# A retention layer on eight cores: new orders of work, constants made on chip, smaller rotation tables

## The chip, the cores and the metric

The kernel runs on all 8 cores of one Trainium2 chip. Each core computes one sequence of 1024 tokens by itself; nothing passes between cores. The metric is the device time in microseconds (us) of the slowest core. The engines are called by their profile names beside their own: PE is TensorE (PEld its weight loads), DVE is VectorE, ACT is ScalarE, POOL is GpSimd, SP is SyncE, which here only issues DMAs.

## The reference, cut to what matters

```python
h = concat(token_table[ids], category_table[ids])          # 1024 x 256 per core
x = layernorm(h)
Q, K = xpos(x @ W_Q), xpos(x @ W_K, downscale=True)        # 8 heads of 32, rotated pairs with a decay
V = x @ W_V
Y = ((Q @ K^T) * D) @ V                                    # D causal, a power of gamma per head
Yn = (Y - mean) / sqrt(var + eps) * gn_weight + gn_bias    # mean and variance over each head's 32
h = h + (silu(x @ W_G) * Yn) @ W_O
y = layernorm(h)
q_lhs, q_rhs = int8 values of y (a scale per row) and of rhs (a scale per column)
h = h + (q_lhs @ q_rhs) * lhs_scale * rhs_scale
```

## The kernel before

The 1024 tokens are 8 tiles of 128. Every engine runs a list of steps that is written out by hand in `ORDER` (lines 49 to 109), each step being a function with a tile number. The order of an engine is strict; engines wait for each other by semaphores inside the steps.

**Loading.** SP issues the loads (L325 to L350): the token ids, two thirds of W_Q, W_K, W_V (`w_sb`, 256 KB each; parts 0 and 1 are Q and K, part 2 is V), the identity, the rotation tables `rot_sb` in groups of tiles (`TABLES`; per token 256 cosines and 512 sines, the sines once with a minus sign and once without), the third part of the weights, W_G, the causal mask, `head_mean` (a block matrix of 1/32), and later the rest. POOL issues one indirect DMA a tile (`gather`, L372), which fetches 128 rows of 1 KB of `h0`.

**Steps of a tile.** DVE takes statistics (`stats1` L475, `aggregate1` L479). ACT computes the reciprocal deviation with a logarithm and an exponential for a group of tiles (`log_var1` L894, `rstd1` L899; groups (0), (1, 2), (3, 4), (5, 6, 7)), DVE the shift (`shift1` L485), ACT the normalised tile (`normalise1` L904; for tile 0 DVE, L491). PE transposes it (`transpose_x` L683). The transposed tile is kept as a high part in fp32r (`split_high`, ACT L909) and a rest (`split_low`, DVE L496), and the weights too (`high_weights` ACT L875 and L878, `split_weights` DVE L451, `split_gate` POOL L378, and `centre_v`, DVE L441 and L443, which takes each head's mean out of W_V ahead of them). A product is then high x high, high x low and low x high: `project_qk` (L698, the first two) and `project_qk_rest` (L703, the third), `project_v` (L713), `gate_product` (L724, L728; tiles in pairs, two halves). `rotate` on DVE (L506, L507) makes the cosine and the sine product out of PSUM, `add_rotated` on POOL (L385) adds them, PE transposes the sum (`transpose_qk` L736), ACT copies it (`copy_qk`). `scores`, the masking (half by ACT and POOL, `copy_scores` and `mask_scores` L390, half by DVE, `copy_masked` L514), `update` (the state of the tile, L746), `add_state`, `recall` and `retain` (Y from the state and from the scores), `square_y`, `variance` (L800), `log_variance`, `y_rstd`, `scale_y`, `gate_y`, `output` (L810), `residual`, the row maximum, `quantise`, `transpose_q`, `ffn`, `dequantise`, `add_result` and `store` follow. `warm_up` (L844) is a product of zeros on PE that nobody reads.

**Banks.** The projection of Q and K of a tile fills one PSUM bank of 128 x 512. By `QK_BANK` it is `bank_qk`, or that of Y for tiles 1 and 3. The projection after it into the same bank waits until DVE has rotated the tile in it:

```python
                after(rotated, qk_tile[bank] + 1)
                qk_tile[bank] = t
```

## Time and profile before

| | us |
|---|---|
| median of the 3 runs | 85.25 |
| lowest and highest run | 84.86, 87.32 |
| the profiled execution, whole time | 84.94 |
| its span from first to last instruction, slowest core (core 1) | 82.9 |
| spans of the eight cores | 80.8 to 82.9 |
| busy: PE, PEld | 70.8 (85%), 56.7 |
| busy: DVE, ACT, POOL | 54.7 (66%), 49.2, 35.1 |

The span is what the trace covers; the profiled execution took 2.04 us more than it. In the profile a line such as L683 is a line of the kernel before. Busy PE time is not PE at its peak, since matmuls overlap and their ends are modelled.

### The profile page before, as it was taken

What the parts mean: (1) busy time and instruction counts of PE and PEld (TensorE: products, weight loads), DVE (VectorE), ACT (ScalarE), POOL (GpSimd) and SP (SyncE); (2) the same over time, 40 slices, a digit from 0 to 9 for tenths busy, and PEclk for the clock granted to TensorE, in tenths of its full rate; (3) what the DMA queues carried; (4) which work ended last, traced back from release to release, by engine and by line L of the source; (5) the groups of instructions that cost most, each with busy time, mean ns of one, the idle gap of its engine ahead of it and who ended that gap; (6) DMA issues with size and microseconds to landing.
All of it is one profiled execution on the core that took longest, in us unless ns stands there. A gap on an engine that the chain in (4) does not pass through costs nothing.

```text
span 82.9 us, 2167 instructions; the slowest of 8 cores (80.8 to 82.9 us)
## 1 busy us (share of the span) xinstructions
PE 70.8 (85%) x812; PEld 56.7 (68%) x812; DVE 54.7 (66%) x155; ACT 49.2 (59%) x133; POOL 35.1 (42%) x42
## 2 busy tenths in 40 slices
PE   4998181999699999999999999999999998896510
PEld 4997151886489999987877686867776767665200
DVE  1000915999956878976466062977897689889990
ACT  6023212636899656458846467575679598998700
POOL 0187785055160706604734030314349562526730
PEclk9999999999999999999999999999999999999995
DMA  0698897987707950000000000000000000011333
GB/s 2 86 229 138 166 283 209 339 130 291 242 7 196 362 209 4 0 8 0 0 4 8 0 0 0 8 0 0 8 0 8 0 0 0 0 63 67 126 136 118
DMA packets 4217, 7.14 MB, mean 86 GB/s; under 512 B 752, under 2 KB 3184, under 8 KB 4080
## 3 DMA queue, kind: packets, MB, share of 16 engines
q1 hardware_dynamic: 3824, 5.97, 25.0%
q0 software_dynamic: 384, 1.05, 5.3%
q8 instruction: 6, 0.10, 0.4%
q14 instruction: 3, 0.02, 0.1%
HBM read 5.97 MB, written 1.05 MB: 85 GB/s over the span
## 4 chain that ended last, share of the span: by engine, by line
PE 60%; DMA 11%; DVE 11%; ACT 6%; issue 5%; POOL 3%; DVEq 0%
PE bank_o L810 9%; DMA h<-in_table,ids_sb 8%; PE bank_s L713 7%; PE bank_s L758 6%; PE bank_y L782 5%; PE bank_y L770 5%; PE bank_qk L698 5%; PE bank_s L724 5%; PE bank_qkt L736 4%; PE bank_s L800 4%; DMA ids_sb<-in_ids 3%; PE bank_qk L703 3%; POOL h L372 3%; PE bank_s L728 2%; PE bank_o L746 2%
## 5 line engine op out<-in xcount | busy, mean ns | idle before, releaser
L385 POOL TENSOR_TENSOR qk_rot<-rot_cos,rot_sin 128x512 f32<-128x512 f32 x8 | 10.3, 1282 | 14.6 <-DVE rot_sin L507 14.6
L390 POOL TENSOR_SCALAR_AFFINE_SELECT sT<-sT 128x512 f32<-128x512 f32 x8 | 5.1, 634 | 16.0 <-ACT sT L923 16.0
L372 POOL DMA_INDIRECT h<-in_table,ids_sb x8 | 8.2, 1020 | 5.1 <-DMA ids_sb<-in_ids 3.3
L844 PE MATMUL bank_qkt<-zeros 128*128 128x128 f32 x52 | 8.9, 340 | 1.1 <-DVE zeros L622 1.1
L475 DVE BATCH_NORM_STATS2 stats_sb<-h 128x6 f32<-128x256 f32 x8 | 3.2, 415 | 9.4 <-DMA h<-in_table,ids_sb 9.4
L844 PEld LDWEIGHTS bank_qkt<-zeros 128*128 128x128 f32 x52 | 8.6, 252 | 1.2 <-DVE zeros L622 1.1
L514 DVE TENSOR_TENSOR sT<-bank_s,causal 128x512 f32<-128x512 f32 x8 | 5.5, 689 | 5.3 <-PE bank_s L758 5.1
L810 PE MATMUL bank_o<-wo_sb,zT 128*128 128x257 f32 x32 | 8.8, 396 | 0.1
L810 PEld LDWEIGHTS bank_o<-wo_sb,zT 128*128 128x128 f32 x32 | 5.5, 190 | 1.7 <-DVE h2c L577 0.7
L416 POOL TENSOR_TENSOR res<-deq,h 128x256 f32<-128x256 f32 x6 | 4.3, 732 | 5.3 <-DVE deq L614 5.3
L923 ACT COPY sT<-bank_s 128x512 f32<-128x512 f32 x8 | 4.7, 586 | 2.4 <-PE bank_s L758 2.4
L703 PE MATMUL bank_qk<-w_hi,xT_lo 128*128 128x512 f32 x12 | 4.2, 432 | 2.1 <-issue 2.1
L401 POOL TENSOR_SCALAR h<-h2c 128x256 f32<-128x256 f32 x6 | 5.5, 920 | 1.1 <-DVE h2c L577 1.1
L758 PE MATMUL bank_s<-qkT 32*128 32x128 f32 x128 | 5.8, 296 | 0.0
L683 PE MATMUL bank_s<-ident,xhat 128*128 128x128 f32 x16 | 3.2, 283 | 2.8 <-DVE xhat L491 2.0
L758 PEld LDWEIGHTS bank_s<-qkT 32*128 32x128 f32 x128 | 4.3, 185 | 1.7 <-issue 1.7
L928 ACT ACTIVATE gates<-bank_s 128x256 f32<-128x256 f32 x8 | 3.1, 383 | 3.7 <-PE bank_s L728 3.7
L496 DVE TENSOR_TENSOR xT_lo<-bank_s,xT_hi 128x256 fp32r<-128x256 f32 x8 | 3.3, 417 | 2.9 <-ACT xT_hi L909 2.9
L782 PE MATMUL bank_y<-sT,v_sb 128*32 128x128 f32 x128 | 5.1, 276 | 0.0
L913 ACT COPY v_sb<-bank_s 128x256 f32<-128x256 f32 x8 | 3.0, 369 | 3.5 <-PE bank_s L713 3.5
L918 ACT COPY qkT<-bank_qkt 128x512 f32<-128x512 f32 x8 | 4.7, 588 | 0.5 <-PE bank_qkt L736 0.5
L736 PE MATMUL bank_qkt<-ident,qk_rot 128*128 128x128 f32 x32 | 4.9, 276 | 0.0
(107 smaller groups left out, 186.4 us busy)
## 6 DMA issues: line engine op xcount, KB each, us to landing
rot_sb<-in_rot_t SPq DMA_DIRECT2D x1, 1536.0 KB, 9.0
out<-res SPq DMA_DIRECT2D x8, 128.0 KB, 1.8
w_sb<-in_w_qkv SPq DMA_DIRECT2D x3, 256.0 KB, 4.3
rot_sb<-in_rot_t SPq DMA_DIRECT2D x2, 384.0 KB
rot_sb<-in_rot_t SPq DMA_DIRECT2D x1, 768.0 KB, 6.3
wg_sb<-in_w_g SPq DMA_DIRECT2D x1, 256.0 KB, 4.4
wo_sb<-in_w_o SPq DMA_DIRECT2D x1, 256.0 KB, 4.9
rhs_sb<-in_rhs SPq DMA_DIRECT2D x1, 256.0 KB, 4.9
```

The costliest lines, as they stand in the source:

```text
L372: pool.indirect_dma_start(h0[:, t, 0:D], None, table, bass.IndirectOffsetOnAxis(ap=ids_sb[:, t:t + 1], axis=0))\
L385: nc.gpsimd.tensor_tensor(qk_rot[:, t % QK_RING, :], rot_cos[:, t % RING, :], rot_sin[:, t % RING, :], ALU.add).then_inc(rot_added, 1)
L390: nc.gpsimd.affine_select(out=sT[:, t % RING, 0:2, :, :], in_=sT[:, t % RING, 0:2, :, :], compare_op=ALU.is_ge, fill=0.0, base=0, pattern= ...
L401: nc.gpsimd.tensor_scalar(h2[:, t, :], h2c[:, t, 0:D], h2c[:, t, D:], None, ALU.add)\
L514: nc.vector.tensor_tensor(sT[:, t % RING, 2:4, :, :], ps_s[:, 2:4, :].rearrange("p h (g n) -> p h g n", n=P), causal[:, :].unsqueeze(1).un ...
L703: ins = pe.matmul(qk_bank(t), xT_lo[:, t, k, :], w_hi[:, k, QK_CUT], start=False, stop=(k == KC - 1))
L713: ins = pe.matmul(ps_v, x[:, t, k, :], w[:, k, V_CUT], start=(n + k == 0), stop=(n == 2 and k == KC - 1))
L736: ins = pe.transpose(bank_qkt[:, m, :], qk_rot[:, t % QK_RING, m * P:m * P + P], ident[:, :])
L758: ins = pe.matmul(ps_s[:, h, g * P:g * P + P], qkT[rows, t % QK_RING, HG + g, :], qkT[rows, t % QK_RING, g, :], start=True, stop=True)
L782: ins = pe.matmul(ps_y(t)[rows, g * P:g * P + P], v_sb[:, t, g * P + h * HD:g * P + h * HD + HD], sT[:, t % RING, h, g, :], start=t + g == ...
L810: ins = pe.matmul(ps_out, zT[:, t % RING, k, :], wo_sb[:, k, :], start=(k == 0), stop=(k == KC - 1))
L844: pe.matmul(bank_qkt[:, 0, :], zeros[:, :], zeros[:, :], start=True, stop=True)
```

## The change

- **Constants.** The identity and the causal mask are made by POOL ahead of its gathers (a fill and an `affine_select` each), `head_mean` by DVE (a fill, four small fills and a copy into `head_mean_r`). Their three loads of 64 KB are gone. PE waits for the identity by `constants`, no longer by `loaded_ident`.
- **Sines.** The table has each sine once, without a sign: 512 values a token where there were 768. `rotate` reads the sines with the same broadcast as the cosines. `add_rotated` is two POOL instructions of 256 columns, a subtraction for one half of each pair and an addition for the other.
- **Loads.** SP no longer waits for the second part of the weights before it issues the third, nor for the third before W_G. The tables come in five groups, and the last does not wait for `rotated`.
- **Banks.** Tile 2 is projected into the output's bank, tile 4 (and no longer 3) into Y's.
- **First product.** `project_qk` waits for the low parts of the weights only ahead of its second half.
- **Orders.** The lists of all four computing engines are new. In the list of DVE `split_weights 1` stands behind `aggregate1 1`, `rotate 0` behind `shift1 2`; in that of ACT `high_weights 3` stands behind `normalise1 3`; PE transposes tile 0 of Q and K much later and has one warm-up less ahead of its list.
- **Kept.** `SPLIT_SQUARES` is empty, so the variance is still one fp32 product; the steps for a split one are defined and not issued, and `head_mean_r` is read by nobody. `GATHERS_FIRST` is above the last tile in both kernels (8 and 99), so it does nothing.

```diff
-WARM_UP = 14
+WARM_UP = 13
-TABLES = ((0, 1), (1, 2), (2, 4), (4, 8))
+TABLES = ((0, 1), (1, 2), (2, 4), (4, 6), (6, 8))
-QK_BANK = {1: "y", 3: "y"}
+QK_BANK = {1: "y", 2: "o", 4: "y"}
+SPLIT_SQUARES = ()
...
     "tensor": """
-        warm_up 0  warm_up 1  warm_up 2  warm_up 3  warm_up 4  transpose_x 0  warm_up 5  warm_up 6  warm_up 7
-        project_qk 0  project_qk_rest 0  warm_up 100  warm_up 101  transpose_x 1  warm_up 102  warm_up 103
-        project_qk 1  transpose_x 2  project_qk_rest 1  transpose_qk 0  project_qk 2  project_qk_rest 2  project_v 0
-        transpose_x 3  gate_product 0  update 0  project_v 1  project_qk 3  transpose_x 4  gate_product 1
-        transpose_qk 1  project_qk_rest 3  transpose_x 5  gate_product 2  project_v 2  transpose_x 6  gate_product 3
...
+        warm_up 0  warm_up 1  warm_up 2  warm_up 3  transpose_x 0  warm_up 4  warm_up 5  warm_up 6  warm_up 100
+        project_qk 0  warm_up 101  warm_up 102  warm_up 103  warm_up 104  transpose_x 1  project_qk_rest 0
+        project_qk 1  transpose_x 2  project_qk_rest 1  project_v 0  project_qk 2  project_qk_rest 2  transpose_x 3
+        project_v 1  project_qk 3  project_v 2  transpose_x 4  gate_product 0  project_qk 4  transpose_qk 0
+        project_qk_rest 3  gate_product 1  transpose_qk 1  transpose_x 5  project_qk_rest 4  gate_product 2
+        project_qk 5  transpose_x 6  gate_product 3  project_qk_rest 5  transpose_qk 2  gate_product 4
+        transpose_x 7  project_v 3  gate_product 5  project_qk 6  scores 0  update 0  project_qk_rest 6
+        transpose_qk 3  gate_product 6  project_v 4  gate_product 7  transpose_qk 4  update 1  retain 0  scores 1
+        project_qk 7  variance 0  project_qk_rest 7  recall 1  scores 2  update 2  retain 1  transpose_qk 5
+        project_v 5  variance 1  recall 2  retain 2  update 3  scores 3  update 4  transpose_qk 6  recall 3
...
     "vector": """
-        stats1 0  aggregate1 0  split_weights 0  normalise1 0  split_weights 1  stats1 1  stats1 2  aggregate1 1
-        aggregate1 2  split_low 0  shift1 1  stats1 3  rotate 0  split_low 1  centre_v 0  aggregate1 3  stats1 4
-        split_low 2  aggregate1 4  split_weights 2  shift1 2  stats1 5  stats1 6  stats1 7  aggregate1 5
-        aggregate1 6  aggregate1 7  rotate 1  shift1 3  split_low 3  split_low 4  rotate 2  split_low 5  centre_o 0
...
+        stats1 0  aggregate1 0  split_weights 0  normalise1 0  stats1 1  aggregate1 1  split_weights 1  stats1 2
+        aggregate1 2  split_low 0  shift1 1  centre_v 0  split_low 1  stats1 3  split_weights 2  stats1 4
+        aggregate1 3  aggregate1 4  stats1 5  split_low 2  shift1 2  aggregate1 5  rotate 0  stats1 6  stats1 7
+        split_low 3  aggregate1 6  aggregate1 7  rotate 1  rotate 2  shift1 3  split_low 4  rotate 3  split_low 5
+        rotate 4  centre_o 0  split_low 6  rotate 5  split_low 7  copy_masked 0  add_state 0  rotate 6
+        quantise_rhs 0  add_state 1  copy_masked 1  rotate 7  add_state 2  copy_masked 2  scale_y 0  gate_y 0
...
     "scalar": """
         high_weights 0  high_weights 1  log_var1 0  rstd1 0  split_high 0  log_var1 1  rstd1 1  normalise1 1
-        split_high 1  normalise1 2  split_high 2  high_weights 2  high_weights 3  log_var1 2  rstd1 2  normalise1 3
-        normalise1 4  copy_v 0  log_var1 3  split_high 3  rstd1 3  load_silu 0  gate 0  copy_qk 0  split_high 4
-        normalise1 5  gate 1  normalise1 6  copy_v 1  split_high 5  gate 2  normalise1 7  gate 3  split_high 6
...
+        normalise1 2  split_high 1  high_weights 2  split_high 2  log_var1 2  rstd1 2  copy_v 0  normalise1 3
+        high_weights 3  split_high 3  normalise1 4  copy_v 1  log_var1 3  rstd1 3  split_high 4  load_silu 0  gate 0
+        copy_qk 0  normalise1 5  gate 1  split_high 5  normalise1 6  copy_v 2  copy_qk 1  gate 2  split_high 6
+        normalise1 7  gate 3  gate 4  split_high 7  copy_v 3  gate 5  copy_qk 2  copy_scores 0  gate 6  copy_qk 3
...
     "gpsimd": """
-        gather 0  gather 1  gather 2  gather 3  gather 4  gather 5  gather 6  gather 7  add_rotated 0  split_gate 0
-        add_rotated 1  add_rotated 2  double_means 0  add_rotated 3  add_rotated 4  mask_scores 0  add_rotated 5
-        mask_scores 1  add_rotated 6  mask_scores 2  mask_scores 3  mask_scores 4  add_rotated 7  mask_scores 5
-        mask_scores 6  add_mean 0  add_mean 1  add_mean 2  mask_scores 7  add_mean 3  add_mean 4  add_result 0
-        add_mean 5  add_result 1  add_result 2  add_result 3  add_result 4  add_result 5""",
+        gather 0  gather 1  gather 2  gather 3  gather 4  gather 5  gather 6  gather 7  split_gate 0  add_rotated 0
+        double_means 0  add_rotated 1  add_rotated 2  add_rotated 3  mask_scores 0  add_rotated 4  mask_scores 1
+        add_rotated 5  mask_scores 2  add_rotated 6  mask_scores 3  add_rotated 7  add_mean 0  mask_scores 4
+        mask_scores 5  mask_scores 6  mask_scores 7  add_mean 1  add_mean 2  add_mean 3  add_mean 4  add_result 0
+        add_result 1  add_mean 5  add_result 2  add_result 3  add_result 4  add_result 5""",
...
             sp.dma_start(ids_sb[:, :], ids).then_inc(loaded_ids, 16)
-            for k in range(2):
+
+            def load_w(k):
                 sp.dma_start(w_sb[:, :, W_CUTS[k]], w_qkv[:, :, W_CUTS[k]]).then_inc(loaded_w[k], 16)
-            sp.dma_start(ident[:, :], ident_d).then_inc(loaded_ident, 16)
 
             def load_rot(k):
                 a, b = TABLES[k]
                 sp.dma_start(rot_sb[:, a:b, :], rot_t[:, a:b, :]).then_inc(loaded_rot[k], 16)
 
+            load_w(0)
+            load_w(1)
             sp.wait_ge(loaded_w[0], 16)
             load_rot(0)
-            sp.wait_ge(loaded_w[1], 16)
-            sp.dma_start(w_sb[:, :, W_CUTS[2]], w_qkv[:, :, W_CUTS[2]]).then_inc(loaded_w[2], 16)
+            load_w(2)
             sp.wait_ge(loaded_rot[0], 16)
             load_rot(1)
-            sp.wait_ge(loaded_w[2], 16)
             sp.dma_start(wg_sb[:, :, :], w_g).then_inc(loaded_g, 16)
-            for dst, src in ((causal[:, :], causal_d), (head_mean[:, :], mean_d), (gn_sb[:, :], gn)):
-                sp.dma_start(dst, src).then_inc(loaded_late, 16)
+            sp.dma_start(gn_sb[:, :], gn).then_inc(loaded_late, 16)
             sp.wait_ge(gathered[5], 16)
             load_rot(2)
-            sp.wait_ge(gathered[7], 16)
+            sp.wait_ge(gathered[6], 16)
+            load_rot(3)
             sp.dma_start(wo_sb[:, :, 0:D], w_o).then_inc(loaded_o, 16)
             sp.dma_start(rhs_sb[:, :, :], rhs).then_inc(loaded_rhs, 16)
-            sp.wait_ge(rotated, 2)
-            load_rot(3)
+            load_rot(4)
...
+            def split_pairs(x):
+                return x.rearrange("p (h s e) -> p h s e", s=2, e=HD // 2)
...
-                nc.gpsimd.tensor_tensor(qk_rot[:, t % QK_RING, :], rot_cos[:, t % RING, :], rot_sin[:, t % RING, :],
-                                        ALU.add).then_inc(rot_added, 1)
+                for s, op in enumerate((ALU.subtract, ALU.add)):
+                    ins = nc.gpsimd.tensor_tensor(split_pairs(qk_rot[:, t % QK_RING, :])[:, :, s, :],
+                                                  split_pairs(rot_cos[:, t % RING, :])[:, :, s, :],
+                                                  split_pairs(rot_sin[:, t % RING, :])[:, :, s, :], op)
+                ins.then_inc(rot_added, 1)
...
+            def constant(n, made, fill, compare):
+                nc.gpsimd.memset(made[:, :], 1.0 - fill).then_inc(constants, 1)
+                pool.wait_ge(constants, n + 1)
+                nc.gpsimd.affine_select(out=made[:, :], in_=made[:, :], compare_op=compare, fill=fill, base=0,
+                                        pattern=[[1, P]], channel_multiplier=-1).then_inc(constants, 1)
+
+            constant(0, ident, 1.0, ALU.not_equal)
+            constant(2, causal, 0.0, ALU.is_ge)
...
-                cos = rot_sb[:, t, 0:D].rearrange("p (h e) -> p h e", e=HD // 2).unsqueeze(2)\
-                    .to_broadcast([P, 2 * HEADS, 2, HD // 2])
+                cos, sin = (rot_sb[:, t, k * D:k * D + D].rearrange("p (h e) -> p h e", e=HD // 2).unsqueeze(2)
+                            .to_broadcast([P, 2 * HEADS, 2, HD // 2]) for k in range(2))
                 qk = qk_bank(t)
                 nc.vector.tensor_tensor(pairs(rot_cos[:, t % RING, :]), pairs(qk), cos, ALU.mult)
                 nc.vector.tensor_tensor(pairs(rot_sin[:, t % RING, :]), pairs(qk)[:, :, ::-1, :],
-                                        pairs(rot_sb[:, t, D:]), ALU.mult).then_inc(rotated, 1)
+                                        sin, ALU.mult).then_inc(rotated, 1)
 
...
+            nc.vector.memset(head_mean[:, :], 0.0).then_inc(mean_made, 1)
+            dve.wait_ge(mean_made, 1)
+            for h in range(HPG):
+                rows = slice(h * HD, h * HD + HD)
+                nc.vector.memset(head_mean[rows, rows], 1.0 / HD).then_inc(mean_made, 1)
+            dve.wait_ge(mean_made, 1 + HPG)
+            nc.vector.tensor_copy(head_mean_r[:, :], head_mean[:, :]).then_inc(mean_made, 1)
...
             def project_qk(t):
-                after(low_w, 2)
+                after(high_w, 2)
...
                 for n, w in enumerate((w_hi, w_lo)):
+                    if n:
+                        after(low_w, 2)
                     for k in range(KC):
...
-            pe.wait_ge(loaded_ident, 16)
+            pe.wait_ge(constants, 2)
...
+                if t in SPLIT_SQUARES:
+                    pe.wait_ge(y2_low, among(SPLIT_SQUARES, t))
+                    pe.matmul(ps_var, head_mean_r[:, :], y2_hi[:, t % RING, :], start=True, stop=False)
+                    pe.matmul(ps_var, head_mean_r[:, :], y2_lo[:, t % RING, :], start=False, stop=True).then_inc(var_done, 1)
+                    return
...
-    cos_t = np.empty((SEQ, 2, HEADS, half))
-    sin_t = np.empty((SEQ, 2, HEADS, 2, half))
+    both = np.empty((SEQ, 2, 2, HEADS, half))
...
-        sin_t[:, m, :, 0, :] = -sin_t[:, m, :, 1, :]
...
+        both[:, 0, m] = amp * np.cos(ang)[:, None, :]
+        both[:, 1, m] = amp * np.sin(ang)[:, None, :]
...
-        "ident": np.eye(P, dtype=np.float32),
-        "head_mean": np.kron(np.eye(HPG), np.full((HD, HD), 1.0 / HD)).astype(np.float32),
-        "causal": np.triu(np.ones((P, P), np.float32)),
```

## Rows read from the trace of the kernel before

**Rows 1.** The page's busy tenths, core 1, 40 slices of 2.07 us

```profile
PE   4998181999699999999999999999999998896510
DVE  1000915999956878976466062977897689889990
```

**Rows 2.** Span of each core and its mean granted clock

```profile
core 0: 80.8 us, clock 0.983
...
core 1: 82.9 us, clock 0.989
```

**Rows 3.** Timeline of PE, cores 0 and 1, transposition of tile 3 (start, us)

```profile
19.74 0.44 PE L683 MATMUL bank_s<-ident,xhat 128*128 128x128 f32 x2 [0.73 <-ACT xhat L904]
...
21.78 0.44 PE L683 MATMUL bank_s<-ident,xhat 128*128 128x128 f32 x2 [0.82 <-ACT xhat L904]
```

**Rows 4.** The chain that ended last, in order of time, core 1 (start, us)

```profile
6.42 6.85 DMA h<-in_table,ids_sb
...
21.13 0.61 ACT xhat L904
```

**Rows 5.** Timeline of DVE, core 1, 9 to 21 us

```profile
9.87 0.68 DVE L451 TENSOR_TENSOR w_lo<-w_sb,w_hi 128x512 fp32r<-128x512 f32 x1
...
12.23 0.43 DVE L475 BATCH_NORM_STATS2 stats_sb<-h 128x6 f32<-128x256 f32 x1 [1.68 <-DMA h<-in_table,ids_sb]
...
13.29 0.43 DVE L475 BATCH_NORM_STATS2 stats_sb<-h 128x6 f32<-128x256 f32 x1 [0.63 <-DMA h<-in_table,ids_sb]
...
15.13 0.69 DVE L506 TENSOR_TENSOR rot_cos<-bank_qk,rot_sb 128x512 f32<-128x512 f32 x1
...
15.74 0.68 DVE L507 TENSOR_TENSOR rot_sin<-bank_qk,rot_sb 128x512 f32<-128x512 f32 x1
...
16.67 0.68 DVE L441 TENSOR_REDUCE wv_mean<-w_sb 128x16 f32<-128x512 f32 x1
...
20.06 1.03 DVE L485 SCALAR_TENSOR_TENSOR shift_sb<-mv,rstd_sb 128x2 f32<-128x2 f32 x1
```

**Rows 6.** Groups of instructions by line, DVE (busy us, mean ns)

```profile
L496 DVE TENSOR_TENSOR xT_lo<-bank_s,xT_hi 128x256 fp32r<-128x256 f32 x8 | 3.3, 417 | 2.9 <-ACT xT_hi L909 2.9
...
L479 DVE BATCH_NORM_AGGREGATE mv<-stats_sb 128x2 f32<-128x6 f32 x8 | 1.1, 167 | 0.1
```

**Rows 7.** Timeline of ACT, core 1, the weights' high parts

```profile
18.45 0.62 ACT L875 CAST w_hi<-w_sb 128x512 fp32r<-128x512 f32 x1 [0.34 <-DVE w_sb L443]
18.98 0.61 ACT L878 CAST wg_hi<-wg_sb 128x512 fp32r<-128x512 f32 x1
```

**Rows 8.** Timeline of POOL, core 1

```profile
3.77 1.17 POOL L372 DMA_INDIRECT h<-in_table,ids_sb  x1 [3.26 <-DMA ids_sb<-in_ids]
...
16.51 1.28 POOL L385 TENSOR_TENSOR qk_rot<-rot_cos,rot_sin 128x512 f32<-128x512 f32 x1 [2.70 <-DVE rot_sin L507]
19.67 1.40 POOL L378 TENSOR_TENSOR wg_lo<-wg_sb,wg_hi 128x512 fp32r<-128x512 f32 x1 [1.88 <-ACT wg_hi L878]
...
38.55 0.63 POOL L390 TENSOR_SCALAR_AFFINE_SELECT sT<-sT 128x512 f32<-128x512 f32 x1 [3.36 <-ACT sT L923]
...
74.56 1.44 POOL L416 TENSOR_TENSOR res<-deq,h 128x256 f32<-128x256 f32 x2 [1.52 <-DVE deq L614]
```

**Rows 9.** The page's DMA queue of SP, and core 1's window of 5 us

```profile
q1 hardware_dynamic: 3824, 5.97, 25.0%
...
5.00:10.00 5.00, 2.98 (x22) 2.79 (x21) 1.67 (x5) 1.73 (x4) 3.79 (x4) 1.00 0.95 169
```

**Rows 10.** The chain that ended last, PE's steps (start, us)

```profile
24.10 0.93 PE bank_y L698 x4
...
25.96 0.44 PE bank_qkt L736 x4
...
27.79 0.71 PE bank_s L713 x6
```

**Rows 11.** Core 6, window of 2 us; the number behind POOL's is the clock

```profile
12.00:14.00 2.00, 2.00 (x7) 1.61 (x6) 0.76 (x4) 1.01 (x3) 0.76 (x1) 0.50 0.94 301
```

101 lines of the change are left out of this document (52 added, 49 removed).

## The prediction

> **What bounds the kernel now.** I first read the page's busy tenths [rows 1]. PE is at 9 in nearly every slice from the tenth to the thirty-fourth and has holes only ahead of that: up to about 21 us it waits for others, from then to about 70 us it is the limit, and in the last six slices DVE is the full one while PE empties. So three stretches have three limits, and an edit is worth something only where it moves the limit of its own stretch.
>
> Then I asked how far the end hangs on the first stretch. The cores run the same program and differ in when their gathers land. Core 0 spans 80.8 us and core 1 82.9 [rows 2]. The last hole of PE ends at the transposition of tile 3, at 19.74 us on core 0 and 21.78 on core 1 [rows 3]. From there to the end it is 80.8 - 19.74 = 61.06 and 82.9 - 21.78 = 61.12 us: two cores that are 2.04 us apart at this point are 2.1 apart at the end. That is the ruler of this prediction. What comes ahead of tile 3's transposition moves the end one for one, and what comes behind it is as long on a late core as on an early one.
>
> What sets the 21.78? The chain of waits shows the gathers up to 13.27 us and, shortly ahead of PE, the normalising of tile 3 by ACT at 21.13 [rows 4]. Between them lies DVE. It waits for tile 1's gather until 12.23 and for tile 2's until 13.29 and has no hole of note afterwards [rows 5]: 13.29 to 21.09 us is DVE working through its list, with the shift that releases ACT standing last. Two things in it aren't needed by tile 3. One is the rotation of tile 0, 15.13 to 16.42. The other is a shift of two columns a partition that took 1.03 us, where an aggregate of hardly more takes 0.17 [rows 6]. POOL's subtraction for W_G ran from 19.67 to 21.07 [rows 8] and the shift, begun at 20.06, ended with it. I read the difference, 0.86, as DVE held off by POOL.
>
> A rule of the Trainium skill (SBUF — State Buffer, section Who interferes with whom) says that VectorE and GpSimd share a pair of ports as an exclusive lock, and that a VectorE instruction with two SBUF inputs contends with a GpSimd one that reads SBUF. The trace agrees with the 1.03 us. It speaks against one edit as well: the rotation's sum becomes two POOL instructions, and more of DVE's small SBUF steps could meet one.
>
> **The change part by part.** I rebuild core 1's start from these rows.
>
> *Landings.* Ahead of tile 1's rows the queues carried the identity (64 KB) and tile 0's table, which loses a third (128 KB): 192 KB less. In the window from 5 to 10 us the core moved 169 GB/s at a DMA share of 0.95, which makes that 1.14 us; by SP's whole queue, 5.97 MB in 25.0% of the span of 82.9, the pace is 288 GB/s and it is 0.67 [rows 9]. Against it, the third part of the weights is issued some 0.7 us sooner, and if half of its 256 KB gets in front, 0.76 us at 169 GB/s is given back. The bounds are 0 and 1.1; I take 0.9, nearer to the upper, as the queues are measured full just then. Tile 1 lands at 11.3 in place of 12.23, tile 2 by 12.4.
>
> *DVE up to the shift.* From 11.3: statistics 0.43 [rows 5], aggregate 0.17 [rows 6], and now the low part of K's weights, 0.68. It used to run at 9.87, inside the wait for tile 1 [rows 5]; behind the aggregate its cover is gone. This gives 12.58. Then statistics of tile 2, aggregate, `split_low 0`, ACT's logarithm and exponential, shift: before, 13.29 to 15.13 less one statistics of 0.43 that stood in it, so 1.41, and 13.99. Centring W_V follows, from its reduction at 16.67 [rows 5] to ACT's copy at 18.45 [rows 7], 1.78: 15.77. Then `split_low 1` 0.42 [rows 6], statistics of tile 3 0.43, low part of W_V 0.68 (its high part is ready at 15.77 + 0.62 = 16.39 [rows 7]), statistics of tile 4 0.43, two aggregates 0.34: 18.07. Statistics of tile 5 and `split_low 2` take 0.85 and cover ACT's two small steps: 18.92. The shift, without the stall, is put at the aggregate's 0.17: 19.09. ACT normalises tile 3 in 0.61 [rows 4] and PE follows within 0.04: **19.74 in place of 21.78**, 2.04 us sooner. What went is the rotation of 1.29 and the stall of 0.86; what came is a low part in the open, and a statistics of tile 5.
>
> *PE in this stretch.* It must not be late itself. Tile 1 is normalised at 14.6. High and low parts of tile 1 put `project_qk 1` at some 15.7. Such a step costs 0.93, its rest half of it, 0.46, `project_v` 0.71 [rows 10]. The low part of W_V comes at 17.3, and `project_v 0`, `project_qk 2` and its rest make 2.1 us: 19.4. PE is ready 0.3 us ahead of tile 3, a thin margin. The low part of K's weights comes at 12.6, later than before, but the first half of `project_qk 0` no longer waits for it, and the second has until 14.6.
>
> *What PE owes.* The transposition of tile 0's Q and K, 0.44 [rows 10], used to lie ahead of tile 3 and now lies behind it. It is paid inside PE's full stretch. The other steps ahead of tile 3 are the same ones.
>
> *Banks.* Moving the rotation back is possible because tile 2's projection goes to the output's bank and waits for no rotation. The first to wait for tile 0's rotation is `project_qk 3`: rotation at 19.3 to 20.6, PE there after the transposition and `project_v 1` at 20.7. Covered, by little. `project_qk 4` waits in the same way for tile 1's rotation in Y's bank, behind which nothing of DVE is queued but tile 2's.
>
> *POOL.* The sum of 512 columns takes 1.28; two of 256 took 1.44 together in the result's additions [rows 8]. The bounds are 1.28 and twice that; 1.44, of the same shape, is the nearest row. That is 0.16 a tile, off the path: the transpositions behind it stand at least a microsecond further on in PE's list. Making the two constants is not in the trace. A mask over 512 columns took 0.63 [rows 8]; four instructions over 128 columns lie between nothing and 2.5 us. They start by 0.5 and the ids land at 3.5, POOL having been idle for 3.26 until then [rows 8], so even 2.5 is hidden; beyond 3 us each microsecond would delay every gather. W_G's low part moves behind `normalise1 3`, past the shift it held up, and `gate_product 0` moves back as well, so its 1.40 still has cover.
>
> *DVE's constants* are seven small fills and a copy from 1.2 us on. At no more than 0.43 each (a pass over 256 columns [rows 5]) they are done by 4.7; the first gather lands after 7.
>
> *SP.* W_G, the tables and the rest come sooner and in fewer bytes. Tables 2 and 3 and W_O are now queued together behind gathers 5 and 6, so gather 7 competes with them; its statistics stand after 20.5 in the new list. Nothing.
>
> *Behind tile 3.* PE's steps are a permutation of the same ones. I followed the lists step by step and found that PE always has its operands, the closest being the masking of tile 0, which POOL now does ahead of `add_rotated 4` (half a microsecond to spare). I put this at nothing, by the ruler's equal 61.06 and 61.12.
>
> **The sum.** -2.04 + 0.44 = -1.60 us against the profiled execution's 84.94 gives **83.3 us**. The median of the runs shown is 85.25, 0.31 above the profiled execution; against it, 83.3 is 2.3% less. What a measurement of this kernel can tell from no change is about 2%, 83.55 to 86.96.
>
> **The rivals.**
>
> *More than that* (82.2). The rotation of tile 7 stood in the middle of DVE's late work and now comes some 12 us sooner. In the last slices DVE is full [rows 1], so the removal of up to 1.37 us (0.69 + 0.68 [rows 5]) could shorten the end, by perhaps 1.1. Against it: up to slice 34 PE is the full one, and such work was in DVE's holes.
>
> *Most of it isn't there* (84.3 to 85.1). If tile 1's rows still land at 12.2, the low part of K's weights stands behind them and all is 0.93 us later than in the sum: 84.3. If a shift meets a POOL instruction again, 0.86 more, 85.1. For it: DMA is full either way and the third part of the weights comes sooner. By the skill's rule on the shared ports it would be this case if W_G's subtraction met `shift1 2`; by the order it can't, since it now waits for `normalise1 3`.
>
> *Slower* (87.0). PE's clock. Core 6 had a granted clock of 0.50, the level of 1.2 GHz, from 12 to 14 us [rows 11], having idled around 8 to 10 us; core 1 kept 1.00. At home that cost little, because DVE was the limit there. Now PE has only 0.3 us of margin ahead of tile 3. The new list has one warm-up less at the start and holds the second half of `project_qk 0` back. If the clock of the slowest core is low through the whole stretch from 14.6, two projections of 0.93, three rests of 0.46 and 0.71 for V, 3.95 us, take that again: 83.3 + 3.95 - 0.3 = 87.0. It decides once PE's steps between tiles 1 and 3 run at 0.50 for the whole stretch; a single window of 2 us costs 1.7 and ends at 85.0, inside no change.
>
> **How the numbers follow.** The forecast's case 0.50 (own range 82.7 to 84.2), more 0.14, most of it missing 0.28, slower 0.08. The range takes in "more" and the missing gain up to 85.1: 82.2 to 85.1. Faster by over 2% means under 83.55: all of "more" and some two thirds of the forecast's case, 0.48. Slower by over 2%: most of the last case, 0.07. The rest, 0.45, is within 2%.
>
> **What the profile would show.** The identity's wait on PE doesn't show. Tile 1's statistics begin near 11.3 and tile 3's transposition near 19.7 on the slowest core, a shift of well under 0.3 us ahead of it. From there to the end it is 61.1 + 0.44. POOL's additions come in pairs of 0.72. PE has no hole behind tile 3. I am wrong if the slowest core's statistics of tile 1 begin after 12, if PE's hole moves to `project_qk 3` or 4, if the end lies more than 62 us behind tile 3, or if a clock under 1.00 shows between 12 and 20 us.

## The result, and the profile after

The changed kernel takes 83.17 us, median of 4 runs (82.3 to 84.24), against 85.22 for the kernel before in the same series (84.86 to 87.32). The ratio is 0.967, 95% interval 0.961 to 0.973: faster by 3.3%. The forecast was 83.3 us. The four executions took 82.3, 82.46, 83.89 and 84.24 us. The profiled one took 82.3 us; its slowest core spans 80.6. In some executions the cores of a die show a lower clock and end later: a ratio leaves these out, and none is given for experiments 1 and 8, where all were of this kind, nor for 6 and 12, where three and two of four were, so that the times of these four are leads only.

The page's busy tenths, core 7, 40 slices of 2.02 us, against [rows 1]:

```profile
PE   4993297499999999999999999999999998997500
...
DVE  3101985499956897097448594875597967999980
```

PE is full from the ninth slice on (16 us), where before it was from the twelfth (its last hole lay in slice eleven and ended at 21.78 us). The last hole is now in slice eight, at 14 to 16 us.

Next the spans, as in [rows 2]: span and mean granted clock of each core of the changed kernel.

```profile
core 0: 80.5 us, clock 0.972
core 1: 79.6 us, clock 0.984
...
core 5: 80.5 us, clock 0.995
...
core 7: 80.6 us, clock 0.993
```

The cores now lie within 1.1 us of each other; before they lay within 2.1. The ruler, PE's transposition of tile 3, reads as follows in its timeline, core 1 and core 7 (start, us), against 19.74 and 21.78 in [rows 3].

```profile
18.00 0.38 PE L719 MATMUL bank_s<-ident,xhat 128*128 128x128 f32 x2
...
19.00 0.38 PE L719 MATMUL bank_s<-ident,xhat 128*128 128x128 f32 x2
```

Neither row has an idle time in brackets: PE came from other work. From here to the end it is 79.6 - 18.00 = 61.60 and 80.6 - 19.00 = 61.60 us. Read so on all eight cores:

| kernel | transposition of tile 3, by core 0 to 7 | mean | from there to the end |
|---|---|---|---|
| before | 19.74 21.78 21.22 21.38 20.19 20.45 20.57 20.46 | 20.72 | 61.06 to 61.41 |
| changed | 19.08 18.00 18.42 18.10 18.65 19.04 18.75 19.00 | 18.63 | 61.38 to 61.60 |

So tile 3 comes 2.09 us sooner on the mean, 2.70 on the latest core (21.78 to 19.08), and the rest of the kernel is about 0.3 us longer.

DVE's list up to the shift, the timeline of core 7, answers to [rows 5] and [rows 6].

```profile
7.82 0.43 DVE L504 BATCH_NORM_STATS2 stats_sb<-h 128x6 f32<-128x256 f32 x1 [5.53 <-DMA h<-in_table,ids_sb]
...
9.39 0.42 DVE L504 BATCH_NORM_STATS2 stats_sb<-h 128x6 f32<-128x256 f32 x1
9.84 0.18 DVE L508 BATCH_NORM_AGGREGATE mv<-stats_sb 128x2 f32<-128x6 f32 x1
9.94 0.66 DVE L480 TENSOR_TENSOR w_lo<-w_sb,w_hi 128x512 fp32r<-128x512 f32 x1
10.52 0.42 DVE L504 BATCH_NORM_STATS2 stats_sb<-h 128x6 f32<-128x256 f32 x1
...
12.55 0.76 DVE L472 SCALAR_TENSOR_TENSOR w_sb<-wv_mean,w_sb 128x256 f32<-128x256 f32 x2
15.22 0.42 DVE L525 TENSOR_TENSOR xT_lo<-bank_s,xT_hi 128x256 fp32r<-128x256 f32 x1 [1.91 <-ACT xT_hi L953]
...
17.73 0.16 DVE L514 SCALAR_TENSOR_TENSOR shift_sb<-mv,rstd_sb 128x2 f32<-128x2 f32 x1
...
17.90 0.66 DVE L535 TENSOR_TENSOR rot_cos<-bank_qk,rot_sb 128x512 f32<-128x512 f32 x1
```

The statistics of tile 1 start at 9.39 without any wait, not at 11.3. The shift takes 0.16 in place of 1.03, and the rotation stands behind it. But DVE isn't full any more: it has a hole of 1.91 us, released by ACT. ACT and PE of the same core show where it comes from.

```profile
11.95 1.09 ACT L948 ACTIVATE xhat<-h,shift_sb,rstd_sb 128x256 f32<-128x256 f32 x2 [0.23 <-issue]
14.75 0.37 ACT L953 CAST xT_hi<-bank_s 128x256 fp32r<-128x256 f32 x1 [1.70 <-remote]
```

```profile
12.70 0.41 PE L719 MATMUL bank_s<-ident,xhat 128*128 128x128 f32 x2
...
15.17 0.73 PE L736 MATMUL bank_y<-w_hi,xT_hi 128*128 128x512 f32 x2 [1.60 <-ACT xT_hi L953]
...
18.53 0.63 PE L741 MATMUL bank_o<-w_hi,xT_lo 128*128 128x512 f32 x2
```

Tile 1 was transposed by 13.11, and ACT, free since 13.04, began to copy it at 14.75. The profile names no engine of this core as what released it, only "remote". On cores 4 to 7 the copy starts 1.65 to 2.05 us behind the transposition's start, on cores 0 to 3 0.44 to 0.50. Here is a core without the stall, core 1, ACT:

```profile
12.57 1.10 ACT L948 ACTIVATE xhat<-h,shift_sb,rstd_sb 128x256 f32<-128x256 f32 x2 [0.23 <-DVE shift_sb L514]
13.76 0.37 ACT L953 CAST xT_hi<-bank_s 128x256 fp32r<-128x256 f32 x1
...
17.08 0.61 ACT L948 ACTIVATE xhat<-h,shift_sb,rstd_sb 128x256 f32<-128x256 f32 x1
```

From `project_qk 1` on PE has no hole on either core: 15.17 to 19.00 and 14.19 to 18.00, 3.83 and 3.81 us. Tile 3 was normalised at 17.69 on core 1, 0.31 before PE took it. So tile 3 waits for PE, not for DVE.

This splits the first stretch in two at ACT's copy of tile 1's high part. In the kernel before, core 1 has it at 15.86 and tile 3 at 21.78, 5.92 us later:

```profile
15.86 0.37 ACT L909 CAST xT_hi<-bank_s 128x256 fp32r<-128x256 f32 x1 [0.53 <-PE bank_s L683]
```

| kernel | start of tile 1's copy, mean of the cores | from it to tile 3's transposition, by core 0 to 7 | mean |
|---|---|---|---|
| before | 14.46 | 5.59 5.92 6.63 6.63 5.93 6.97 5.77 6.71 | 6.27 |
| changed | 14.38 | 4.24 4.24 4.24 4.26 4.26 4.25 4.25 4.25 | 4.25 |

So 2.02 of the 2.09 us are gained behind the copy, where PE's chain now has the same length on every core, and less than 0.1 ahead of it.

Two more readings. POOL's timeline on core 7 has the constants and the first sums:

```profile
0.79 0.20 POOL L440 MEMSET ident<- 128x128 f32 x1 [0.29 <-POOLq L1125]
...
1.74 0.29 POOL L442 TENSOR_SCALAR_AFFINE_SELECT causal<-causal 128x128 f32<-128x128 f32 x1
2.74 1.18 POOL L379 DMA_INDIRECT h<-in_table,ids_sb  x1 [0.70 <-DMA ids_sb<-in_ids]
...
20.51 1.44 POOL L393 TENSOR_TENSOR qk_rot<-rot_cos,rot_sin 128x256 f32<-128x256 f32 x2
```

And the clock, in windows of 2 us, core 0 (the number behind POOL's is the granted clock):

```profile
10.00:12.00 2.00, 2.00 (x13) 1.81 (x13) 1.79 (x6) 0.66 (x2) 1.41 (x2) 0.77 1.00 220
12.00:14.00 2.00, 2.00 (x9) 1.81 (x9) 1.52 (x4) 1.31 (x4) 0.95 (x1) 0.50 0.89 282
14.00:16.00 2.00, 2.00 (x10) 1.49 (x10) 0.68 (x3) 0.89 (x2) 0.00 (x0) 0.88 0.83 178
```

PE is full there and at half clock; tile 3 comes at 19.08, against 18.00 to 18.42 on cores 1 to 3 of the same die.

### The profile page after: what moved, and what is told of

It is laid out like the page before. It is cut to its first block, busy times and chain, and to the rows that moved or that the text cites. A ratio compares the mean times of both kernels' runs of the same rounds, so it can differ in the third digit from the quotient of the medians.

```text
span 80.6 us, 2179 instructions; the slowest of 8 cores (79.5 to 80.6 us)
## 1 busy us (share of the span) xinstructions
PE 69.1 (86%) x810; PEld 55.6 (69%) x810; DVE 54.9 (68%) x161; ACT 49.9 (62%) x133; POOL 37.0 (46%) x54
## 4 chain that ended last, share of the span: by engine, by line
PE 67%; DVE 7%; issue 7%; ACT 6%; DMA 5%; another core or an unknown queue 2%; SPq 0%; DVEq 0%; ACTq 0%
PE bank_o L854 9%; PE bank_s L751 7%; PE bank_s L796 7%; DMA w_sb<-in_w_qkv 5%; PE bank_y L820 5%; PE bank_y L808 5%; PE bank_qk L736 5%; PE bank_s L762 5%; PE bank_qkt L774 5%; PE bank_s L844 4%; PE bank_y L736 3%; PE bank_qk L741 3%; PE bank_s L766 2%; PE bank_o L784 2%
## 5 line engine op out<-in xcount | busy, mean ns | idle before, releaser
L393 POOL TENSOR_TENSOR qk_rot<-rot_cos,rot_sin 128x256 f32<-128x256 f32 x16 | 11.5, 742 | 1.1 <-DVE rot_sin L536 1.1
L888 PE MATMUL bank_qkt<-zeros 128*128 128x128 f32 x50 | 7.7, 319 | 1.1 <-DVE zeros L651 1.1
L888 PEld LDWEIGHTS bank_qkt<-zeros 128*128 128x128 f32 x50 | 7.4, 233 | 1.2 <-DVE zeros L651 1.1
L953 ACT CAST xT_hi<-bank_s 128x256 fp32r<-128x256 f32 x8 | 3.0, 372 | 5.7 <-PE bank_s L719 3.0
L570 DVE SCALAR_TENSOR_TENSOR yn<-bank_y,gn_sb,y_rstd 128x128 f32<-128x128 f32 x14 | 4.3, 346 | 1.9 <-ACT y L978 0.9
L982 ACT ACTIVATE ln_var<-bank_s,eps_col 128x256 f32<-128x256 f32 x7 | 3.3, 473 | 3.4 <-PE bank_s L844 3.2
L535 DVE TENSOR_TENSOR rot_cos<-bank_qk,rot_sb 128x512 f32<-128x512 f32 x5 | 3.4, 682 | 2.9 <-issue 1.5
L583 DVE SCALAR_TENSOR_TENSOR zT<-yn,gn_sb,gates 128x128 f32<-128x128 f32 x14 | 5.4, 423 | 0.0
```

The costliest lines, as they stand in the source:

```text
L393: ins = nc.gpsimd.tensor_tensor(split_pairs(qk_rot[:, t % QK_RING, :])[:, :, s, :], split_pairs(rot_cos[:, t % RING, :])[:, :, s, :], spli ...
L583: nc.vector.scalar_tensor_tensor(zT[:, t % RING, g, :], yn[:, t % RING, g, :], gn_sb[:, HG + g:HG + g + 1], gates[:, t // 2, g, t % 2, :], ...
L888: pe.matmul(bank_qkt[:, 0, :], zeros[:, :], zeros[:, :], start=True, stop=True)
```

## The experiments

Times are medians of 4 to 12 runs each; a ratio is to the kernel before on the same chip. The interval of no experiment lies wholly beyond 2% on either side, so the readings rest on the traces. "Tile 3" is the start of its transposition, the mean over the eight cores of the one profiled execution: before 20.72, changed 18.63. It is finer than the time, but it holds that execution's draw of landings. "The stretch behind the copy" is the time from tile 1's copy to tile 3: before 5.59 to 6.97, changed 4.24 to 4.26.

**1 and 2. The two halves of the change.** First the lists, banks and warm-ups alone, on the kernel before:

```diff
-WARM_UP = 14
+WARM_UP = 13
...
+QK_BANK = {1: "y", 2: "o", 4: "y"}
 ORDER = {   # the changed kernel's lists in place of the old ones
```

> The kernel before with the new order lists, the new banks and 13 warm-ups at the start; its loads, signed sines, single addition on POOL, loaded constants and the wait for the low weights ahead of the whole of project_qk stay. Theory A (VectorE's list ahead of tile 3 is what shortened): most of the gain is here, a ratio of 0.972 to 0.985 to the kernel before, tile 3's transposition at a median over the cores of about 19.2 us (20.5 before, 18.7 in the changed kernel), and no shift of 1 us ahead of it. Theory B (the bytes taken off the queues are what shortened): less than a third of the gain, 0.988 or more, tile 3 at 20 or later, because the new list puts the low part of the second weights behind tile 1's rows and now waits for it.

Measured: 89.67 us (88.09 to 93.34), beside 84.96 to 90.14 for the kernel before on this chip. Tile 3 came at 18.92, as early as intended, but from there to the end it took 63.9 to 68.8 us. The slowest core, 5, shows it in DVE's timeline:

```profile
26.41 0.42 DVE L495 TENSOR_TENSOR xT_lo<-bank_s,xT_hi 128x256 fp32r<-128x256 f32 x1 [0.42 <-ACT xT_hi L908]
31.95 0.69 DVE L505 TENSOR_TENSOR rot_cos<-bank_y,rot_sb 128x512 f32<-128x512 f32 x1 [5.12 <-DMA rot_sb<-in_rot_t]
```

The old loads hold the last tables back until two tiles are rotated (`sp.wait_ge(rotated, 2)`). With the second rotation moved back to 20.25 to 21.50 us, they are issued that late, and the rotation of tile 4 waits 5.12 us for its table, on the other cores 2.74 to 5.14. The steps queued behind it on DVE wait too, and at last PE does, 2.15 to 4.55 us. Core 5, PE:

```profile
35.16 0.69 PE L682 MATMUL bank_s<-ident,xhat 128*128 128x128 f32 x2 [4.54 <-DVE xT_lo L495]
```

On cores 4 and 6 (holes of 2.54 and 2.15) the clock stayed at 1.00 and the end is 64.2 and 63.9 behind tile 3; on core 5 it then fell to 0.50 until 40 us, and the end is at 68.8. The expectation of a gain missed: the lists need the new loading sequence. The stretch behind the copy, though, is 4.24 to 4.26 on seven cores and 5.06 on core 1.

Then everything but the lists, on the changed kernel:

```diff
-WARM_UP = 13
+WARM_UP = 14
...
 ORDER = {   # the lists and banks of the kernel before
```

> The changed kernel with the old order lists, the old banks and 14 warm-ups: what is left of the change is the loads, the unsigned sines, the constants made on chip and the split wait. Theory A: 0.99 to 1.0 of the kernel before, the shift ahead of tile 3 is again 1 us long under GpSimd's subtraction, tile 3 at a median of about 20.2 us. Theory B: 0.975 to 0.985, tile 3 at 19.3.

Measured: 84.8 us (84.46 to 87.75), ratio 0.992 [0.984, 1.000]. Tile 3 at 20.72, as before on the mean (the cores differ, 19.59 to 21.56), and 61.1 to 61.3 us from there; the stretch behind the copy is 6.07 to 6.79. With the old lists, fewer bytes, made constants, unsigned sines and new loads don't move tile 3.

**3. The lists with the new loading sequence, on the old bytes.** SP takes the changed kernel's sequence: the last wait goes, the waits ahead of the third part of the weights and of W_G too, and the tables come in five parts:

```diff
-            sp.wait_ge(rotated, 2)
-            load_rot(3)
+            sp.wait_ge(gathered[6], 16)
+            load_rot(3)
...
+            load_rot(4)
```

> The kernel before with the new lists and banks, and now with the new sequence of SyncE too (five groups of tables, none waiting for a rotation). Bytes, signed sines, loaded constants and the wait ahead of the whole of project_qk stay old. Theory C (the orders alone lost because tiles 4 to 7's table, asked for behind the second rotation, kept tile 4's rotation waiting for 5 us): that wait is gone, the end is 61.4 to 61.7 us behind tile 3 again and the ratio to the kernel before is 0.98 to 0.995. Rival (the signed sines or another part of the old body cost it): still 64 us or more behind tile 3.

Measured: 84.77 us (84.37 to 85.02), ratio 0.995 [0.988, 1.002]; tile 3 at 19.34, the end 61.4 to 61.7 us behind it. The five microseconds of experiment 1 are gone, so the wait was their cause. The stretch behind the copy is 4.24 to 4.26 on all eight cores, on the old bytes: it comes from the lists. Seven cores have tile 3 at 18.09 to 19.67. Core 5 has it at 21.26 and sets the time, and its ACT shows why:

```profile
8.12 0.20 ACT L898 ACTIVATE rstd_sb<-ln_var 128x1 f32<-128x1 f32 x1
12.79 0.37 ACT L908 CAST xT_hi<-bank_s 128x256 fp32r<-128x256 f32 x1 [4.47 <-remote]
```

It looks like the stall of the changed kernel, ahead of tile 0's copy this time (that transposition began at 8.82) and more than twice as long, on one core of eight. It was not expected here.

**4. The bytes put back** into the changed kernel: tables half as wide again (768 values a token in place of 512) and three loads of 64 KB, with nothing else changed.

```diff
-        rot_sb = sb("rot_sb", [P, TILES, 2 * D])
+        rot_sb = sb("rot_sb", [P, TILES, 3 * D])
...
+            sp.dma_start(spare[:, 0, :], spare_d).then_inc(spare_loaded, 16)
```

> The changed kernel with only its bytes put back: the table is 768 values a token wide again (the last 256 are read by nobody) and three blocks of 64 KB are loaded where the constants were, into a tile that nobody reads. Theory A with the landings as small as the other cores suggest (tile 1's rows came 0.4 us sooner in the median, not 0.9): 1.003 to 1.007 of the changed kernel, tile 3 later by 0.3 to 0.6. Theory B: tile 3 later by 1 us or more, a ratio to the kernel before of 0.98 or more.

Measured: 84.22 us (83.77 to 84.38), ratio 0.983 [0.970, 0.995]. Tile 1's statistics hardly move (mean 9.57, changed 9.40); tile 2's start at 12.33, where the kernel of experiment 5, on the same chip and without these bytes, has 10.96. DVE's timeline, core 7:

```profile
8.70 0.43 DVE L510 BATCH_NORM_STATS2 stats_sb<-h 128x6 f32<-128x256 f32 x1
...
11.76 0.43 DVE L510 BATCH_NORM_STATS2 stats_sb<-h 128x6 f32<-128x256 f32 x1 [1.84 <-DMA h<-in_table,ids_sb]
```

Tile 3 is at 19.95, 1.3 later. About half of that is clock: on cores 2, 3, 6 and 7 PE idled 2.00 to 2.50 us ahead of tile 1's transposition, its granted clock was then 0.50 from 16 to 18 us, and the stretch behind the copy is 5.40 to 5.66; on the other four it is 4.24 to 4.26. (Core 4 idled 2.41 and kept its clock.) Core 2's window, the number behind POOL's being the clock:

```profile
16.00:18.00 2.00, 2.00 (x7) 1.51 (x7) 1.77 (x6) 0.00 (x0) 0.00 (x0) 0.50 1.09 290
```

What the bytes are worth is less sure than the pair of 12.33 and 10.96 says. In other executions without them tile 2's statistics started between 10.85 (experiment 8) and 11.98 (experiment 10) on the mean, and in experiment 3, with the old bytes, at 11.80. So they are worth somewhere between nothing and 1.4 us at tile 2's rows in these lists, and nothing seen at tile 1's.

**5. Rotation 0 back ahead of the shift.**

```diff
-  ... shift1 1  centre_v 0 ... aggregate1 5  rotate 0  stats1 6
+  ... shift1 1  rotate 0  centre_v 0 ... aggregate1 5  stats1 6
```

> The changed kernel with one step moved back in VectorE's list: tile 0's rotation right behind the first shift, as in the kernel before; nothing else. Theory A with the ruler (what stands ahead of tile 3 moves the end one for one): tile 3 later by 1.0 to 1.3 us in the median, the end as well, ratio to the kernel before 0.980 to 0.985. Rival (TensorE's own steps, or ScalarE's wait for the second transposition, are the limit of this stretch by now and the rotation hides under it): later by 0.3 us or less.

Measured: 86.69 us (86.3 to 87.53), ratio 1.015 [1.003, 1.027]; tile 3 at 21.59, 2.96 later: twice and more what the 1.29 of its two instructions say. DVE, core 2:

```profile
12.25 0.16 DVE L513 SCALAR_TENSOR_TENSOR shift_sb<-mv,rstd_sb 128x2 f32<-128x2 f32 x1 [0.29 <-ACT rstd_sb L942]
15.24 0.69 DVE L534 TENSOR_TENSOR rot_cos<-bank_qk,rot_sb 128x512 f32<-128x512 f32 x1 [2.83 <-PE bank_qk L740]
15.85 0.68 DVE L535 TENSOR_TENSOR rot_sin<-bank_qk,rot_sb 128x512 f32<-128x512 f32 x1
```

In the new list of PE the rest of tile 0's projection stands behind the transposition of tile 1. The rotation waits for it, and what is queued behind it on DVE waits too. Then PE stands 2.10 us for `split_low 1` and runs 20 to 22 us at a clock of 0.50. The clock fell so on cores 2, 4 and 5, which have tile 3 at 22.10 to 23.00, the others at 20.07 to 21.95. The two lists belong together.

**6. W_G's high part back ahead of the logarithm.**

```diff
-  ... split_high 2  log_var1 2  rstd1 2  copy_v 0  normalise1 3  high_weights 3
+  ... split_high 2  high_weights 3  log_var1 2  rstd1 2  copy_v 0  normalise1 3
```

> The changed kernel with one step moved in ScalarE's list: the high part of W_G ahead of the logarithm of tiles 3 and 4, so that GpSimd's subtraction for W_G starts ahead of the shift again. Theory A with the lock between VectorE and GpSimd: the shift ahead of tile 3 takes 0.6 to 1.0 us in place of 0.16 and tile 3 is 1.0 to 1.4 us later. Rival (no lock; the 1 us in the kernel before was VectorE's own): the shift stays at 0.16 and tile 3 is later by ScalarE's copy alone, 0.3 to 0.6 us.

Measured: 86.42 us (83.96 to 88.47; the profiled execution 83.96). Tile 3 at 19.90, 1.27 later. DVE, POOL and PE, core 3:

```profile
17.86 0.92 DVE L514 SCALAR_TENSOR_TENSOR shift_sb<-mv,rstd_sb 128x2 f32<-128x2 f32 x1 [0.98 <-ACT rstd_sb L943]
```

```profile
17.48 1.28 POOL L385 TENSOR_TENSOR wg_lo<-wg_sb,wg_hi 128x512 fp32r<-128x512 f32 x1 [4.60 <-ACT wg_hi L922]
```

```profile
19.47 0.44 PE L719 MATMUL bank_s<-ident,xhat 128*128 128x128 f32 x2 [1.20 <-ACT xhat L948]
```

On all eight cores the shift takes 0.90 to 0.93 in place of 0.16 to 0.17 and ends within 0.03 us of POOL's subtraction. That agrees with the Trainium skill (SBUF — State Buffer, section Who interferes with whom), by which a VectorE instruction with two SBUF inputs contends with a GpSimd one that reads SBUF. With ACT's 0.62 ahead of the logarithm PE stands 1.20 us at tile 3. Not all of the 1.27 is the edit's: the stretch behind the copy is 5.26 on the mean, 1.0 longer, and the rest is a later copy of tile 1.

**7. The changed kernel again**, on another chip.

> The changed kernel itself once more, so that the edits beside it have it on the same chip. All theories: from tile 3's transposition to the end 61.4 to 61.6 us on every core, tile 3 at a median of 18.4 to 19.2, ratio to the kernel before 0.96 to 0.975. If tile 3 is at 19.5 or later here, the landings on the chip make part of the differences seen so far between the edits.

Measured: 83.92 us (83.49 to 84.86), ratio 0.988 [0.973, 1.003]: by the time alone this repetition doesn't tell the gain from none, while tile 3 and the 61.4 to 61.6 us behind it repeat. Tile 3 on cores 0 to 7: 18.03 17.97 18.13 17.91 18.73 20.34 18.59 18.91, mean 18.58. The ratio lies above the 0.96 to 0.975 that was expected. On core 5 the ids landed late: its first gather began at 4.11 us, not 2.7, and it ends at 81.8 where the others end at 79.4 to 80.4. ACT's stall is there again on cores 4 to 7.

**8 and 9. The number of warm-ups**, 22 and 8 in place of 13.

```diff
-WARM_UP = 13
+WARM_UP = 22
```

> The changed kernel with 22 products of zeros ahead of TensorE's list in place of 13, so that TensorE idles about 1 us and not 2 to 3 ahead of tile 0's transposition. Theory D (the fallen clock on some cores, 0.50 over 2 to 3 us, is what makes the slowest cores slow): no core falls under 1.00 from 10 to 16 us, the slowest core's tile 3 comes by 19.1 and the whole is 0 to 1% faster than the changed kernel. Rival (the slowest cores are slow because of their landings or ScalarE's wait for tile 1's transposition, about 1.2 us on four cores): no difference of 0.3% or more.

> One edit on the changed kernel: 8 warm-up products ahead of the first transposition's four instead of 13, so five fewer instructions of TensorE and a PE that falls idle about 2 us sooner ahead of tile 0. With 22 of them ScalarE's unexplained stall on cores 4 to 7 grew from 1.7 to 5.5 us. Theory I (the stall depends on how many instructions TensorE has fetched or run by then): it shrinks to under 1 us or goes away with 8, tile 3's transposition on cores 4 to 7 comes at 17.3 to 18.2, the whole kernel at 82 to 83, ratio 0.955 to 0.970, unless the clock takes it back. Theory K (the stall has nothing to do with the count; it depends on the layout of the program or on the draw): 1 to 5 us again on four cores. The clock rival: with PE idle longer ahead of tile 0, a window of 0.50 appears between 10 and 16 us on more cores than in the changed kernel (there core 0 alone between 12 and 14), and each such window costs that core about 1 us at tile 3: 19.0 to 19.5, whole kernel 83.5 to 84.5.

Measured with 22: 88.05 us (87.58 to 88.14). Cores 0 to 3 are the earliest of all, tile 3 at 17.31 to 18.15 and spans of 78.9 to 79.6. Cores 4 to 7 have it at 21.88 to 23.45, and neither theory had expected that. ACT and PE, core 5:

```profile
14.77 0.37 ACT L953 CAST xT_hi<-bank_s 128x256 fp32r<-128x256 f32 x1 [5.50 <-remote]
```

```profile
9.77 0.44 PE L719 MATMUL bank_s<-ident,xhat 128*128 128x128 f32 x2 [0.64 <-issue]
...
15.29 1.04 PE L736 MATMUL bank_qk<-w_hi,xT_hi 128*128 128x512 f32 x2 [4.19 <-ACT xT_hi L953]
```

The stall stands ahead of tile 0's copy, as on core 5 of experiment 3, and lasts 5.50 us; PE is idle for 4.19 of it and comes back at 1.04 us for two products that take 0.71 at full clock. Cores 4, 6 and 7 have it as well, with 4.00 to 5.53 us of idling. In all six executions cores 4, 5 and 7 spanned 83.9 to 86.3 us, where no core of that die passed 82.8 in the six of experiment 7 on the same chip: the long stall went with the count every time. Since one of that kind came with 13 warm-ups too (experiment 3), and the count wasn't separated from the layout of the program, it isn't shown to be the cause.

Measured with 8: 83.63 us (83.39 to 83.69), ratio 0.982 [0.972, 0.991]; tile 3 at 19.37. ACT's copy of tile 1 follows its transposition by 0.41 to 0.94 us on all cores, but that transposition itself is late. Core 2, PE's timeline and its windows:

```profile
10.54 1.91 PE L888 MATMUL bank_qkt<-zeros 128*128 128x128 f32 x8
12.11 1.20 PE L736 MATMUL bank_qk<-w_hi,xT_hi 128*128 128x512 f32 x2
13.11 1.05 PE L736 MATMUL bank_qk<-w_lo,xT_hi 128*128 128x512 f32 x2
13.96 1.77 PE L888 MATMUL bank_qkt<-zeros 128*128 128x128 f32 x8
```

```profile
10.00:12.00 2.00, 1.94 (x9) 1.95 (x10) 1.79 (x7) 0.42 (x2) 1.64 (x2) 0.50 0.88 202
12.00:14.00 2.00, 2.00 (x8) 1.61 (x7) 1.68 (x5) 1.54 (x4) 0.95 (x1) 0.50 0.79 147
```

PE had idled for 4.06 us ahead of tile 0's transposition and then ran at a granted clock of 0.50, the level of 1.2 GHz. It was full from there to tile 1's transposition at 15.57, with the two groups of warm-ups on the way: 1.91 and 1.77 us, where core 7 of the changed kernel takes 1.06 for such a group. So the clock rival took back what the shorter stall gave. The stretch behind the copy is 4.24 to 4.29: what is lost lies ahead of it.

**10 and 11. Which step ACT's stall goes with.** The copy of tile 1's high part goes ahead of the normalising of tile 2, alone and together with 8 warm-ups:

```diff
-        normalise1 2  split_high 1  high_weights 2
+        split_high 1  normalise1 2  high_weights 2
```

> One edit on the changed kernel: in ScalarE's list the copy of tile 1's high part, split_high 1, stands ahead of normalise1 2 instead of behind it. In the changed kernel ScalarE stood still for 1.1 to 1.7 us, released by nothing the profile names, right ahead of split_high 1 on cores 4 to 7 and not on cores 0 to 3. Theory P (the stall is tied to a place in ScalarE's stream, an instruction that isn't there yet): the stall stays at the same count of instructions, so it now stands behind split_high 1, ahead of normalise1 2, split_high 1 follows transpose_x 1 by 0.41 to 0.50 us on all eight cores, and since normalise1 2 is then late by the same amount, tile 3's transposition on cores 4 to 7 is unchanged within 0.4 us (18.6 to 19.0). Theory S (the stall belongs to split_high 1 itself, a signal of TensorE that is late on one die): it stays ahead of split_high 1 at 1.1 to 1.7 us and now holds normalise1 2 and tile 3 behind it, 19.0 to 20.0 on cores 4 to 7. Theory L (it is load on that die at that time, not this instruction): it hits whatever runs at 13 to 15 us, on DVE as well. Cores without a stall: tile 3 within 0.5 us of 18.0 to 18.4. Whole kernel 83 to 84.5, ratio 0.97 to 0.99.

> Both edits at once: 8 warm-up products and split_high 1 ahead of normalise1 2. If the stall depends on TensorE's instruction count (theory I) and stands at a place in ScalarE's stream (theory P), it is under 1 us and stands behind split_high 1: tile 3's transposition at 17.3 to 18.2 on all eight cores, whole kernel 81.5 to 82.8, ratio 0.950 to 0.968, the fastest of all. If it depends on neither, it is as in the changed kernel, 83 to 84, ratio 0.965 to 0.985. If the longer idle time of TensorE lowers the clock at 10 to 16 us on most cores, 83.5 to 84.5.

Measured alone: 84.01 us (83.72 to 84.28), ratio 0.986 [0.971, 1.002]; tile 3 at 19.57. Cores 6 and 7 have the stall, and again ahead of the copy, not ahead of what now follows it. ACT, core 7:

```profile
12.44 0.60 ACT L948 ACTIVATE xhat<-h,shift_sb,rstd_sb 128x256 f32<-128x256 f32 x1 [0.23 <-issue]
14.88 0.37 ACT L953 CAST xT_hi<-bank_s 128x256 fp32r<-128x256 f32 x1 [1.84 <-PE bank_s L719]
```

The transposition had started at 13.18. On the six other cores tile 1 was transposed at 13.97 or later and the copy followed by 0.45. So the stall isn't tied to a place in ACT's stream: it stands where ACT waits for PE's transposition. The 19.57 isn't the price of the edit: tile 2's statistics came at 11.98 in this execution, and cores 1 and 4 ran at 0.53 to 0.61 from 16 to 20 us; on the other six the stretch behind the copy is 4.36 to 4.38, 0.1 longer. Together: 83.41 us (83.0 to 83.65), ratio 0.977 [0.966, 0.988], tile 3 at 19.28, copies 0.41 to 0.65 behind their transposition, clock again low. The hoped-for 82 isn't there.

**12. The low part of K's weights back in its old place.**

```diff
-  ... normalise1 0  stats1 1  aggregate1 1  split_weights 1  stats1 2
+  ... normalise1 0  split_weights 1  stats1 1  aggregate1 1  stats1 2
```

> One edit on the changed kernel: the low part of K's weights, split_weights 1 on VectorE, goes back ahead of the statistics of tile 1, where it used to be hidden behind the wait for tile 1's rows. The prediction priced its new place, behind tile 1's aggregate, at 0.68 us in the open. Theory of the prediction: put back, it is hidden again and tile 3's transposition comes 0.68 us sooner on the slowest core, 18.4 in place of 19.08, whole kernel about 82.5, ratio 0.960. Theory D (tile 1 lands by 9.1 to 10.0 in the changed kernel, sooner than the low part would be done, so in front it delays tile 1 instead and behind it lies in the wait for tile 2's rows): tile 1's statistics 0.2 to 0.7 us later, tile 2's unchanged on cores that wait for its rows (10.9 to 11.6), tile 3 within 0.3 us of the changed kernel's 18.0 to 19.1, whole kernel within 0.5 us, ratio 0.965 to 0.985. Where the stall of ScalarE ends last, on four cores, neither shows.

Measured: 83.19 us (82.36 to 84.05); tile 1's statistics 0.5 us later (9.91), tile 2's the same (11.04, changed 10.93), tile 3 at 18.61. No difference is seen: on five of eight cores DVE then waits for tile 2's rows, and on others PE or ACT's stall ends last, so both places are covered.

No version here is shown to be faster than the changed kernel.

## Why the prediction was right, and where its steps missed

The time came out at 83.17 us against 83.3, and by the forecast mechanism: what is ahead of tile 3's transposition moves the end one for one, and the rotation and the stall of the shift were what could be taken out there. That the two times agree so closely is in part luck. The sum was made for the profiled execution, 1.60 us under 84.94; the profiled execution came out at 82.3, 2.64 under, and 83.17 is the median of two executions near 82.4 and two near 84. Of the 1.04 us that the sum fell short, 0.70 lies in the span (on core 7, now the slowest, tile 3 is at 19.00, 2.78 sooner and not 2.04) and 0.34 outside it (2.04 us before, 1.70 after). Inside the sum the steps did differently.

*The ruler held.* In all kernels with the new lists and their loads, the end lies 61.4 to 61.8 us behind tile 3, on three cores up to 63.1, while tile 3 itself lies anywhere from 17.3 to 23.5. The predicted rise of 0.44 for tile 0's transposed Q and K is 0.25 on the mean; on core 1, from whose 61.12 it was reckoned, it is 0.48. PE has no hole behind tile 3 up to the last steps, as the lists had said.

*The landing term, 0.9, failed.* "Tile 1 lands at 11.3 in place of 12.23" was read off core 1, and core 1 was late for its own reason: its first gather began at 3.77 us [rows 8], the others' at 2.68 to 2.84. Their statistics of tile 1 stood at 9.53 to 10.39 already. The fewer bytes gave nothing at tile 1, and nothing at all with the old lists (experiment 2). With the new ones they may have given up to 1.4 us at tile 2 (experiment 4). Over all cores, everything ahead of the copy of tile 1 together brought less than 0.1 us, not the 0.9 of the term (ACT's stall on cores 4 to 7 takes back some of what came there). About 1 us of the profiled gap between the slowest cores, 21.78 to 19.08, is core 1's draw; experiment 7 shows the changed kernel pay the same draw on core 5.

*The price of K's low part, 0.68 in the open*, was nothing (experiment 12), because tile 1 is there earlier than assumed and tile 2's rows give it cover.

*The rotation, 1.29.* It did leave the path. Put back it costs 2.96, but that is a fact of the new PE list, which the old order didn't have, and on three cores of the clock; it doesn't show that the move gained more than was put down.

*The stall of the shift, 0.86.* Right: 1.03 became 0.16, and putting the cause back brings 0.75 of it. The two terms together are 2.15 us, and the stretch behind the copy became 2.02 shorter. It is 5.59 to 6.97 with the old lists and bytes, 6.07 to 6.79 with the old lists and the fewer bytes, and 4.24 to 4.26 with the new lists and the old bytes: this part of the sum is shown.

*DVE as the limit, PE ready 0.3 us ahead.* It came out the other way round. With tile 1's statistics at 9.4 on the mean (10.00 on core 1), DVE and ACT were done with tile 3 0.3 us before PE on core 1. PE's own chain from `project_qk 1`, 3.8 us where the prediction had 3.7 (15.7 to 19.4), is the limit. It starts when ACT has copied tile 1, and on cores 4 to 7 that copy stood still for 1.2 to 1.6 us, which no step foresaw. So the total is right with errors in it that offset each other: tile 1 put 2 us too late, PE taken for ready, and ACT's stall on one die left out.

*The rivals.* "More than that" (82.2) is nearest to the profiled 82.3, but its mechanism isn't there: the end behind tile 3 became longer, not shorter. The mechanism of "slower" was there for a short spell: core 0, at 0.50 from 12 to 14 us, pays about 1 us (1.7 was put down for one window; the loss here lay ahead of tile 1's transposition). It was one core, and the stalled ones end as late. "Most of it isn't there" is what came of the parts alone: 84.8 for each half that ran cleanly (experiments 2 and 3). The sign of being wrong, a clock under 1.00 between 12 and 20 us, did show on core 0 (0.50, then 0.88) and cost less than the sign supposed. The wait ahead of tile 0's transposition that went with it had grown, from 0.57 to 2.17 us in the old kernel to 1.41 to 3.17; the prediction counted one warm-up less, but by the lists it is two, 17 in place of 19.

*POOL.* The pairs took 1.44, as priced, and the constants were done at 2.03 us, within the bounds. The cover was thinner than written: ids landed at 2.74, not 3.5, so the margin is 0.70, and the upper bound of 2.5 us for the constants, from 0.5 on, would have cost 0.3.

What stays open is the cause of ACT's stall. It is seen on cores 4 to 7 of the changed kernel, in both profiles, and in the kernel before as well:

```profile
14.75 0.37 ACT L909 CAST xT_hi<-bank_s 128x256 fp32r<-128x256 f32 x1 [2.35 <-remote]
```

This is core 3 of the kernel before, with tile 1 transposed at 12.46. Where tile 1's copy is held, it mostly starts at 14.1 to 14.9 us, whenever the transposition was done (at 16.09 on core 5 of experiment 7, whose rows came late); where tile 0's is held, at 12.79 to 14.77. Moving the copy in ACT's list doesn't take the stall elsewhere (experiment 10), and no loading of instructions is seen that would explain it: by the DMA view no packet of an instruction queue moves on core 7 of the changed kernel before 20 us. What releases ACT then wasn't found.

## What to carry over

Read a landing on all cores before it becomes a term: the slowest core of one execution may be slow by its own draw, and a gain worked out from it is not there on the others. An order written by hand is one object over all queues, loads included: the new lists alone ended 63.9 to 68.8 us behind tile 3 in place of 61.4, the rest alone moved tile 3 by nothing, together they gave 3.3%. And when a step leaves the path, ask which engine is next in line there, by how much: here PE, by 0.3 us.

## What the chip showed that was not expected

- ACT, waiting for PE's transposition, began up to 1.8 us later than on the other cores, on up to four cores of one die. It was idle for 4.47 us on one core of experiment 3 and for 4.00 to 5.53 us on four cores of experiment 8. Cause unknown.
- A little more idling went with a lower clock. In the changed kernel PE idled 1.41 to 3.17 us ahead of tile 0's transposition, which took 0.44 on all cores. With 8 warm-ups it idled 3.03 to 4.32 on seven cores, where the same step took 0.69, and 2.57 on core 6, where it took 0.44. The mean granted clock went from 0.972 to 0.995 down to 0.947 to 0.975. The idling alone doesn't decide it: core 7 of experiment 5 idled 3.41 us there and its step took 0.44.
- The ids of one core of eight landed 1.0 us (before) and 1.4 us (experiment 7) late, and that core was the last at the end, 0.4 and 1.4 us behind the next.
- A shift of two columns took 0.16 to 0.17 us alone and 0.90 to 0.93 beside a POOL subtraction (experiment 6), on all eight cores.
